# Two equal token passes with alternating bank halves in the down projection of an attention and gated-FFN kernel

## The edit

The two passes now have 512 tokens each, in one chunk, and every group of both passes takes four banks, alternating between banks 0 to 3 and 4 to 7; the first pass waits for the first 16 slices instead of the first 8. The load of the value weights `wv_b` at the start signals a semaphore of its own, and the key projection waits for the key weights `wk_b` alone.

```diff
@@ -331,7 +331,7 @@
         wkT_d.rearrange("(t p) d -> p t d", p=128)), dma="wkd")
     ev_wv = OP("gpsimd", lambda eng: eng.dma_start(
         wv_b.rearrange("p (t d) -> p t d", t=FT),
-        wvT_d.rearrange("(t p) d -> p t d", p=128)), dma="wkd")
+        wvT_d.rearrange("(t p) d -> p t d", p=128)), dma="wvd")
 
     def p0_vec(eng):
         inv1 = 1.0 / math.sqrt(E)
@@ -497,7 +497,7 @@
             wprev = (ev_kevac.get((slab, hch - 2)) if hch >= 2
                      else ev_kevac.get((slab - 1, H - 2 + (hch % 2))))
             ev_kc[hch] = OP("tensor", p1_k,
-                            waits=[ev_xnt[slab], ev_wv, wprev])
+                            waits=[ev_xnt[slab], ev_wk, wprev])
             if hch == 1:
                 tail_cb()
 
@@ -961,7 +961,7 @@
     ev_h2_last = ev_h2_ev[(IT - 1, UPC - 1)]
 
     ev_z = None
-    ev_z_at = {}
+    ev_zH = None
     for sl in range(NSL):
         sl0 = sl * CS
         ename = "vector"
@@ -1012,29 +1012,23 @@
             ev_stg = OP(ename, p4_s2, waits=[ev_stg])
             src, dst = dst, src
         ev_z = ev_stg
-        ev_z_at[sl] = ev_z
+        if sl == NSL // 2 - 1:
+            ev_zH = ev_z
 
     ev_wd_ld = {}
     ev_dn_mm = {}
     ev_gs = {}
     ev_comb = {}
     ev_outs = []
-    bank_owner = {}
     gld = 0
     gc = 0
     NEOG = FT // 4
-    q4 = TOKF // 4
-    passes = [(0, [q4]), (q4, [3 * TOKF // 8, 3 * TOKF // 8])]
-    for ps, (tk0, chunks) in enumerate(passes):
-        gate_sl = (tk0 + sum(chunks) + CS - 1) // CS - 1
-        ev_zg = ev_z_at[gate_sl]
-        nck = len(chunks)
+    FHT = FH
+    for ps in range(2):
+        tk0 = ps * FHT
+        ev_zg = ev_zH if ps == 0 else ev_z
         for eog in range(NEOG):
             g2 = ps * NEOG + eog
-            if nck == 1:
-                bks = [(g2 % 2) * 4 + e4 for e4 in range(4)]
-            else:
-                bks = list(range(8))
             for it4 in range(IT // K2):
                 slot = gld % NWDR
                 prev_mm = ev_dn_mm.get(gld - NWDR)
@@ -1046,83 +1040,71 @@
                                   "(b p) c -> p b c", p=128))),
                     waits=[ev_u_all, prev_mm], dma="wd%d" % slot)
 
-                def p4_dn(eng, eog=eog, it4=it4, slot=slot, tk0=tk0,
-                          chunks=chunks, bks=bks):
+                def p4_dn(eng, eog=eog, it4=it4, slot=slot, tk0=tk0, g2=g2):
+                    bk0 = (g2 % 2) * 4
                     for iti in range(K2):
                         it = it4 * K2 + iti
-                        off = 0
-                        for ci, cw in enumerate(chunks):
-                            for e4 in range(4):
-                                ins = eng.matmul(
-                                    pb[bks[ci * 4 + e4] if len(chunks) > 1
-                                       else bks[e4]][:, 0:cw],
-                                    wdring[slot][:, iti * 512 + e4 * 128:
-                                                 iti * 512 + e4 * 128 + 128],
-                                    Uap(it, tk0 + off, cw),
-                                    start=(it == 0), stop=(it == IT - 1))
-                            off += cw
+                        for e4 in range(4):
+                            ins = eng.matmul(
+                                pb[bk0 + e4][:, 0:FHT],
+                                wdring[slot][:, iti * 512 + e4 * 128:
+                                             iti * 512 + e4 * 128 + 128],
+                                Uap(it, tk0, FHT),
+                                start=(it == 0), stop=(it == IT - 1))
                     return ins
                 ws = [ev_wd_ld[(ps, eog, it4)]]
                 if it4 == 0:
                     ws += [ev_zg]
-                    ws += [bank_owner.get(b) for b in bks]
+                    ws += [ev_gs.get((g2 - 2, kkk)) for kkk in range(4)]
                 ev_dn_mm[gld] = OP("tensor", p4_dn, waits=ws)
                 gld += 1
 
-            off = 0
-            for ci, cw in enumerate(chunks):
-                for e4 in range(4):
-                    eo = eog * 4 + e4
-                    bk = bks[ci * 4 + e4] if nck > 1 else bks[e4]
-                    par = gc % 2
-                    c0 = tk0 + off
-                    prev2 = ev_comb.get(gc - 2)
-                    prev_out = ev_outs[gc - 1] if gc >= 2 else None
-
-                    ev_g = OP("scalar", (lambda eng, bk=bk, eo=eo, par=par,
-                                         cw=cw:
-                        eng.activation(g_st[:, par * FH:par * FH + cw],
-                                       pb[bk][:, 0:cw], AF.Silu,
-                                       scale=dnvec[:, eo:eo + 1])),
-                        waits=[ev_dn_mm[gld - 1], prev2])
-                    ev_gs[(g2, ci * 4 + e4)] = ev_g
-                    bank_owner[bk] = ev_g
...
-                    gc += 1
-                off += cw
+            for e4 in range(4):
+                eo = eog * 4 + e4
+                par = gc % 2
+                bk = (g2 % 2) * 4 + e4
+                prev2 = ev_comb.get(gc - 2)
+                prev_out = ev_outs[gc - 1] if gc >= 2 else None
+
+                ev_g = OP("scalar", (lambda eng, bk=bk, eo=eo, par=par:
+                    eng.activation(g_st[:, par * FHT:(par + 1) * FHT],
+                                   pb[bk][:, 0:FHT], AF.Silu,
+                                   scale=dnvec[:, eo:eo + 1])),
+                    waits=[ev_dn_mm[gld - 1], prev2])
+                ev_gs[(g2, e4)] = ev_g
...
+                ev_cb = OP("vector", p4_comb,
+                           waits=[ev_g, ev_ss, ev_xf, prev_out])
+                ev_comb[gc] = ev_cb
...
+                gc += 1
```

More of the change, by code:

```diff
@@ new lines, in build_program, with p4_comb @@
+            for e4 in range(4):
[10 more added lines that the diff above has]
+                ev_gs[(g2, e4)] = ev_g
+                ev_ss = OP("scalar", (lambda eng, eo=eo, tk0=tk0, par=par:
+                    eng.dma_start(ss_st[:, par * FHT:(par + 1) * FHT],
+                                  s_dram[eo * 128:(eo + 1) * 128,
+                                         tk0:tk0 + FHT])),
+                    waits=ev_sd_all + [prev2, ev_zg], dma="st%d" % par)
+                ev_xf = OP("scalar", (lambda eng, eo=eo, tk0=tk0, par=par:
+                    eng.dma_start(xf_st[:, par * FHT:(par + 1) * FHT],
+                                  xfT_d[eo * 128:(eo + 1) * 128,
+                                        tk0:tk0 + FHT])),
+                    waits=[prev2, ev_zg], dma="st%d" % par)
+                def p4_comb(eng, par=par):
+                    sch.chain("vector", eng, eng.tensor_mul(
+                        o_st[:, par * FHT:(par + 1) * FHT],
+                        g_st[:, par * FHT:(par + 1) * FHT],
+                        ss_st[:, par * FHT:(par + 1) * FHT]))
+                    return eng.tensor_add(
+                        res_st[:, par * FHT:(par + 1) * FHT],
+                        o_st[:, par * FHT:(par + 1) * FHT],
+                        xf_st[:, par * FHT:(par + 1) * FHT])
+                ev_cb = OP("vector", p4_comb,
+                           waits=[ev_g, ev_ss, ev_xf, prev_out])
+                ev_comb[gc] = ev_cb
+                ev_outs.append(OP("sync", (lambda eng, eo=eo, tk0=tk0,
+                                           par=par:
+                    eng.dma_start(out_d[eo * 128:(eo + 1) * 128,
+                                        tk0:tk0 + FHT],
+                                  res_st[:, par * FHT:(par + 1) * FHT])),
+                    waits=[ev_cb], dma="outd"))
+                gc += 1
```

## What the kernel has to compute

```python
def _L0_ffn_ref(input, SU_ug, SU_dp, Wscale_ug, Wscale_dp, W_up, W_gate, W_down):
    ...
    x = fwht(x * SU_ug) / SCALE
    x_up = x @ W_up.T * (Wscale_ug[:INTER] * SCALE)
    x_gate = x @ W_gate.T * (Wscale_ug[INTER:] * SCALE)
    x = jax.nn.silu(x_gate) * x_up
    x = fwht(x * SU_dp) / SCALE
    x = x @ W_down.T * (Wscale_dp * SCALE)
    ...
xn = _layernorm(x, axis=-1)
s = _L0_attn_ref(xn, L0_attn_Wq, L0_attn_bq, L0_attn_Wk, L0_attn_bk, L0_attn_Wv, L0_attn_bv, L0_attn_Wo, L0_attn_bo)
g = _silu(_L0_ffn_ref(xn, L0_ffn_SU_ug, L0_ffn_SU_dp, L0_ffn_Wscale_ug, L0_ffn_Wscale_dp, L0_ffn_W_up, L0_ffn_W_gate, L0_ffn_W_down))
x = x + s * g
```

## Baseline

| | us |
|---|---|
| time before, median of 3 (4765.6 to 4766.97) | 4766.28 |
| the profiled execution, its own time | 4805.47 |
| span of its slowest core (core 3) | 4803.9 |
| TensorE busy | 3482.2 (72%) |
| VectorE busy | 1868.7 (39%) |
| L1056, down projection, matmuls: busy / idle before | 475.9 / 564.1 |

### Profiler output for the unedited kernel

One profiled execution on the slowest core, in us unless ns is written; L12 is line 12 of the kernel. 1 busy time (PEld: TensorE's weight loads), 2 busy tenths in 40 slices (PEclk: granted clock), 3 DMA queues, 4 the chain that ended last, 5 costly groups with the idle time before them and its releaser, 6 DMA issues.

```text
span 4803.9 us, 63980 instructions; the slowest of 8 cores (4758.4 to 4803.9 us)
## 1 busy us (share of the span) xinstructions
PE 3482.2 (72%) x23739; PEld 1916.4 (40%) x23739; DVE 1868.7 (39%) x3608; ACT 960.5 (20%) x2363; POOL 293.5 (6%) x309
## 2 busy tenths in 40 slices
PE   0599797997977677888876399999998050047777
PEld 0376574765753222222226234444443040034444
DVE  0244444444430366667760610000000899920000
ACT  0111121211211234444441121111115000000000
POOL 0000000000000000000000011111110010011000
PEclk9887898998988777777778699999999585589888
DMA  9223223232332321111113168888885090087664
GB/s 141 28 41 45 43 45 48 44 55 36 50 65 41 76 53 36 36 36 36 36 17 79 24 57 76 78 75 77 76 76 56 0 140 3 0 139 121 112 111 89
DMA packets 640660, 288.08 MB, mean 60 GB/s; under 512 B 521443, under 2 KB 629987, under 8 KB 638179
## 3 DMA queue, kind: packets, MB, share of 16 engines
q0 software_dynamic: 422880, 191.55, 34.5%
q1 hardware_dynamic: 109956, 42.10, 4.0%
q10 hardware_dynamic: 107520, 50.35, 4.0%
HBM read 429.34 MB, written 46.14 MB: 99 GB/s over the span
## 4 chain that ended last, share of the span: by engine, by line
PE 66%; DVE 19%; DMA 5%; issue 3%; SPq 3%; another core or an unknown queue 2%; ACT 1%; DVEq 0%; ACTq 0%; POOLq 0%
PE pb L912 18%; PE pb L530 9%; PE pb L491 9%; PE pb L1056 8%; PE pb L751 5%; PE pb L734 5%; PE pb L730 4%; DVE C L996 3%; DVE C L998 3%; SPq L307 3%; PE pb L816 2%; PE pb L621 2%; DVE rinv L667 2%; DMA wdring<-wdT 2%
## 5 line engine op out<-in xcount | busy, mean ns | idle before, releaser
L912 PE MATMUL pb<-xnTf,wring 128*128 128x512 bf16 x4096 | 885.5, 379 | 1.1 <-ACT xnTf L882 1.1
L1056 PE MATMUL pb<-U,wdring 128*128 128x384 bf16 (+1 forms) x3072 | 475.9, 318 | 564.1 <-ACT g_st L1084 364.9
L763 DVE SCALAR_TENSOR_TENSOR pb<-mwin_s,slopes_l,pb 128x256 f32<-128x256 f16 x1019 | 483.7, 482 | 470.7 <-PE pb L751 450.5
L1056 PEld LDWEIGHTS pb<-U,wdring 128*128 128x128 bf16 x3072 | 305.2, 101 | 734.8 <-issue 591.0
L912 PEld LDWEIGHTS pb<-xnTf,wring 128*128 128x128 bf16 x4096 | 401.0, 98 | 485.6 <-issue 3.4
L491 PE MATMUL pb<-xnT,wk_b 128*128 128x128 bf16 x8192 | 504.1, 227 | 0.0
L491 PEld LDWEIGHTS pb<-xnT,wk_b 128*128 128x128 bf16 x8192 | 490.6, 102 | 10.4 <-issue 0.7
L530 PE MATMUL pb<-wv_b,xnT 128*128 128x512 bf16 x2048 | 476.9, 396 | 15.0 <-DVE vstg L543 15.0
L773 ACT ACTIVATE ET<-pb 128x256 bf16<-128x256 f32 x1019 | 390.2, 384 | 483.9 <-DVE pb L763 394.3
L936 DVE TENSOR_TENSOR U<-A_st,B_st 128x1024 bf16<-128x1024 f32 x64 | 78.4, 1226 | 822.2 <-ACT B_st L928 822.2
L730 PE MATMUL pb<-ET,vh 128*128 128x256 bf16 x1019 | 331.2, 325 | 8.9 <-DMA vh<-v_scr 3.5
(11 more groups left out here) (85 smaller groups left out, 2584.5 us busy)
## 6 DMA issues: line engine op xcount, KB each, us to landing
wdring<-wdT POOLq DMA_DIRECT2D x128, 512.0 KB, 8.9
wring<-wupT POOLq DMA_DIRECT2D x64, 512.0 KB, 7.5
wring<-wgT POOLq DMA_DIRECT2D x64, 512.0 KB, 7.5
xTb<-xT POOLq DMA_DIRECT2D x32, 512.0 KB, 8.4
k_scr<-kstg ACTq DMA_DIRECT2D x32, 512.0 KB, 4.4
v_scr<-vstg ACTq DMA_DIRECT2D x128, 128.0 KB, 1.8
kh<-k_scr SPq DMA_DIRECT2D x16, 1024.0 KB, 5.1
vh<-v_scr SPq DMA_DIRECT2D x16, 1024.0 KB, 9.3
```

The lines of the kernel that those rows point to most:

```text
L763: eng.scalar_tensor_tensor(pb[b4][:, 0:QG], mwin_s[:, coff:coff + QG], slopes_l[:, h:h + 1], pb[b4][:, 0:QG], ALU.mult, ALU.add)),
L912: ins = eng.matmul(pb[bk0 + u][:, 0:UCH], wring[slot][:, ft * 128:ft * 128 + 128], xnTf[:, ft * TOKF + u * UCH:ft * TOKF + u * UCH + UCH], ...
L1056: ins = eng.matmul(pb[bks[ci * 4 + e4] if len(chunks) > 1 else bks[e4]][:, 0:cw], wdring[slot][:, iti * 512 + e4 * 128: iti * 512 + e4 * 1 ...
```

## Timing with the edit

The kernel now needs 3.8% less time.

The kernel after the change takes 4584.2 us where the kernel before took 4768.6 us: a ratio of 0.9615 (95% interval 0.9603 to 0.9627), 184 us less.

The account below looks back on a forecast made before the run. The prediction took the down projection's work behind TensorE's resumption at 4225.9 us to count, paced by near-equal matmuls and weight loads: 360 plus 19 us, 379 in place of 578, 199 less, giving 4567 us, range 4540 to 4612.

Parts of the forecast that it names:

- The resumption stays where it is; the first two groups end before it.: Down projection, first pass: opens at about 3977 us, its two groups end before 4223, TensorE still resumes at 4225.9 us.
- The gaps ahead of the eight-bank groups go.: Down projection behind the slices: six groups of 512 tokens on alternating bank halves remove the gaps, 27 us before the last.
- 3.75 us per load, 360 us for 96 loads.: Down projection behind the slices: TensorE's 3.59 us and the loads' 3.66 us are close, so 3.75 us per load, 360 us.
- The evacuation at the end, 19 us.: Behind the last matmul: four wider blocks in place of eight take 19 us, against 33.5 us before.
- The semaphore of the value weights brings nothing.: First key projection: the separate semaphore removes a wait booked at zero, as both weight loads precede the first activation load.
- Slower, if TensorE were granted half its clock among the many short stops.: Down projection: clock 0.5 throughout gives 7.2 us per load, 691 us, about 4900 us in all; chance of slower 0.02.
- The gain was forecast at 199 us: Down projection behind TensorE's resumption: 379 us together in place of 578 us, 199 us less.

## Afterwards

### Why the prediction was right, and where its sizes were off

The change makes the kernel 184 us faster, and two parts of it share the gain. The main one is that VectorE's combines stand behind all 32 slices in its program, so that only two groups of the first pass get through beside the slices, at 256 tokens and at 512: after the change an evacuation waited 188.5 us for a combine, and TensorE resumed 4 us after the last slice. With 512 tokens in place of 256 these two groups do twice the work in time that was idle anyway. With the boundary alone moved and the eight-bank groups kept, the part behind the slices fell from 578 to 475 us and the kernel took 4664 to 4670 us. The other part is the alternation of four banks: it takes the 475 us to 389, since 89.5 us of gaps go and the evacuation at the end falls from 27 to 20 us, while the loads make the groups 12 us longer in all.

- *The resumption stays where it is; the first two groups end before it.* Right: they end at 4053.8 us, the slices at 4187 us, and TensorE resumes at 4191.1 us (core 4; 4188.1 before). TensorE still idles 137 us there; no run put the combines between the slices, so what that would bring is not shown.
- *The gaps ahead of the eight-bank groups go.* Right: 94.5 us of waits for evacuations before, none after. The Trainium skill, page "Perfetto Trace Analysis", section "Optimizing Tensor Performance", says that independent matmul groups should rotate through different PSUM banks, so that one group's evacuation overlaps the matmuls of the next; this trace agrees, with about 86 us. A run with three passes in place of two (256, 384 and 384 tokens) shows the limit: all groups rotated and the waits for evacuations went, but the weights were read a third time, TensorE waited 148 us for them, and the kernel took 4796 us.
- *3.75 us per load, 360 us for 96 loads.* This is the term that was mis-sized: on the slowest core it was 3.85 us, 370 us (over the eight cores 3.72 to 3.85, so the fastest ones met the forecast). It was put a little above TensorE's 3.59 us (by the row it names, 3.58) and the loads' 3.66 us, as if two near-equal paces disturbed each other a little. Neither was the right input. TensorE alone needs 3.48 us (half the loads left out: 334.2 us for 96), and the 3.66 us had been read beside evacuations of 256 tokens. The rows of the kernel before already had the loads with next to no evacuation: from 3869.6 to 3953.6 us in the first pass, where only two blocks were evacuated, 25 loads took 84.0 us, 3.36 us each. The first and the last of them (timeline of TensorE before, core 3):

```profile
3869.61 1.91 PE L1056 MATMUL pb<-U,wdring 128*128 128x256 bf16 x16 [1.53 <-DMA wdring<-wdT]
...
3953.56 1.91 PE L1056 MATMUL pb<-U,wdring 128*128 128x256 bf16 x16 [1.68 <-DMA wdring<-wdT]
```

  So the pace went from 3.36 us nearly alone (3.29 to 3.43 over the eight cores) to 3.66 beside blocks of 256 tokens (3.52 to 3.78) and 3.85 beside blocks of 512 (3.72 to 3.85). In the changed kernel, leaving out just the loads of `s` and `x` from the third block on put TensorE back in charge and took the kernel to 4544 to 4547 us. The Trainium skill, page "DMA: Bandwidth & Descriptors", section "Issuing engines are not separate DMA queues", says that transfers started by different engines end up on the same 16 DMA engines and interleave. This run is in line with it: the loads taken away were issued by ScalarE, and TensorE's wait for those issued by GpSimd fell from 28.1 to 1.0 us. It does not show whether the two met in the DMA engines or in memory.
- *The evacuation at the end, 19 us.* Right: 19.6 us, 33.5 before.
- *The semaphore of the value weights brings nothing.* Right: put alone into the kernel before, it gave a ratio of 0.9988 (0.9957 to 1.0019), and the key projection had not been waiting.
- *Slower, if TensorE were granted half its clock among the many short stops.* It did not come: the granted clock was 0.99 of full speed through the stretch.

The gain was forecast at 199 us; on cores 3 and 4 it is 190 and 192 us in the stage, and the 10 us of the loads' pace are the difference. The time of the whole kernel fell by 184 us because it is that of the slowest core: the mean span of the eight cores fell by about 191 us (from 4762 in nine executions to 4571 in seven), but the slowest core stands 9 to 17 us above that mean after the change and 4 to 9 before. Why the cores differ more after the change is open.

### What to carry to other kernels

When a pass runs beside another engine's stage, count how much of it can really run there: here the program order of VectorE allowed two groups, so the width of the group decided what was hidden. Rotating half the PSUM banks is worth the evacuation gaps it removes; check that the tiling does not read the weights more often for it, which took back the whole gain where it was tried here. When a pace of loads is carried over to a new shape, take it from a stretch with the traffic of the new shape, or add that traffic: here the pace moved from 3.36 to 3.85 us per load.

### What was not expected of the hardware

In stretches in which weights were loaded all the time, the DMA engines moved 163 GB/s with next to no evacuation beside the loads (kernel before, core 3, 3870 to 3950 us), 173 in the run with three passes, 184 in the first pass's last groups with only the boundary moved, 177 after the change and 171 when the loads of `s` and `x` were left out, at shares of 1.10 to 1.14; with half the weight loads it was 119 at 0.64 (core 1). So neither the rate nor the share told the stage that waited for its loads (177, 1.10) from the one that did not (171, 1.14); only TensorE's waits did. With about 160 KiB of evacuation traffic per weight load of 512 KiB the pace was 3.85 us per load where it had been 3.36, 15% more; part of this is TensorE's own pace of 3.48 us. Whether bytes or packets set the limit of the loads, and what part other cores have in it, these runs do not tell.
